# Experts in blocks of 128 rows: one expert for each half of a 256-row tile, 68 tiles in place of 71

## The chip, the cores and the metric

The kernel runs on one core of one Trainium2 chip. The metric is the device time of one execution in microseconds. Before the change it was 2069.06 us, the median of 3 runs (2068.91 to 2072.56). One more execution was recorded by the profiler: it took 2070.82 us, and the span from its first to its last instruction is 2069.0 us. All rows below are of that execution.

A core has five engines with an instruction queue each: TensorE (PE, matrix products), VectorE (DVE), ScalarE (ACT), GpSimd (POOL) and SyncE (SP, which here only issues DMA transfers). In the profile, PE is the matmuls, PEld their weight loads, and a "q" behind a name (PEldq, SPq) marks what an engine's sequencer does itself: register arithmetic, loads of a value from memory, waits, issuing of DMAs.

## The reference

The whole is two layers of gated cross-attention, each followed by a feed-forward network, on x of 32 batches x 256 rows x 256. The change is in the first feed-forward network, a mixture of 8 experts of which each row goes to 2:

```python
# x: (32, 256, 256) -> xf: 8192 rows of 256; w1, w3: (8, 256, 352), w2: (8, 352, 256)
scores = softmax(xf @ w_router.T)
expert_weights, expert_indices = top_k(scores, 2)
h = silu(einsum('td,edh->eth', xf, w1)) * einsum('td,edh->eth', xf, w3)
y = einsum('eth,ehd->etd', h, w2)
sel = take_along_axis(swapaxes(y, 0, 1), expert_indices[:, :, None], axis=1)
out = sum(expert_weights[:, :, None] * sel, axis=1)
```

The reference computes every expert for every row and picks two; the kernel computes only the two that are picked.

## The kernel before

Four stages follow each other, with a barrier between them: attention_first (with the router), experts, attention_second, ternary_ffn. Constants: P = 128 partitions, B = 32 batches, N = 256 rows, D = 256, KC = D / P = 2 pieces of the contraction, NT = N / P = 2, 8 experts (E), hidden width 352, in three chunks CH of 128, 128 and 96.

**Sending.** In attention_first GpSimd writes each row with an indirect DMA to two places of the DRAM tensor `sent_rows`. Every expert has a room of its own there (ROOM rows), filled from its start. The number of rows of an expert is only known at the end.

**Tables.** At the start of `experts`, VectorE works out from the counts how many blocks of ROWS rows each expert needs, and from that, for each tile, its expert (`owner`) and the first row of its block in `sent_rows` (`row`). The rounded-up sum can't be over 71 tiles of 256 rows, and always all 71 are computed; those beyond the last block read zeros from a spare region. Meanwhile SP writes a block of zeros behind each expert's last row (L1863, 8 DMAs), as the last block of an expert is not full.

**Tiles.** All 71 tiles are written out, without a loop. For one tile:

- SP reads the tile's row number into a register (L1873) and loads the 256 rows to `e_xe` (L1876), four tiles ahead of use. In the end it stores the result rows (L1880).
- PE turns the rows with four transposes (L2027, `turn_tile`) to `e_ps_t`; ACT rounds them to bf16 (`e_xt_hi`, L1915), DVE keeps the rest (`e_xt_lo`, L1997).
- `up`, for each of the three chunks: PE forms x @ w1 and x @ w3 into the two halves of `e_ps_ab`. The weights are the stationary operand, the 256 rows the moving one, and each product is a sum over 2 pieces x 3 terms (high with high, low with high, high with low), so 3 x 2 x 6 = 36 matmuls of 256 columns. ACT applies silu (L1920), DVE multiplies (L2003), POOL takes the low part (L1904).
- `down`: for each 128 rows, h is the stationary operand and w2 the moving one, 9 matmuls of 256 columns, 18 in all, into `e_ps_y`. ACT scales by the router's weight (L1927).

All matmuls of `up` and `down` are recorded at one line, L2020, that of the helper `product`.

Of the kernel before, what the change touches and what calls it, by code (L numbers as in the profile page):

```python
# [14 lines left out]
ALU = mybir.AluOpType  # L15
ACT = mybir.ActivationFunctionType
F32 = mybir.dt.float32
# [3 lines left out]
P = 128  # L21
# [102 lines left out]
E_ALL = 8  # L124
HIDE = 352
PIECE = E_ALL * 3 * D // 2
ROWS = 256
ROOM = B * N + ROWS
SPARE = 7 * ROWS
TILES = 2 * B * N // ROWS + E_ALL - 1  # L130
WIDE = 272

class Shared:

    def __init__(self, nc, ctx, sem):
        def sb(name, shape, dt=F32):
            return ctx.enter_context(nc.sbuf_tensor("k_" + name, shape, dt))

        E = E_ALL  # L140
        self.ident = sb("ident", [P, P])
        self.bases = sb("bases", [P, E])
        self.ends = sb("ends", [P, E])
        self.tri = sb("tri", [P, E, E])
        self.iota = sb("iota", [P, TILES])
        self.starts = sb("starts", [P, TILES])
        self.ones = sb("ones", [P, P], BF16)
        self.seen = sb("seen", [P, E], BF16)
        self.zeros = sb("zeros", [P, ROWS // P, WIDE])
        self.xn = sb("xn", [P, 2, NT, WIDE])  # L150
        self.slot = sb("slot", [P, 2, NT, 2], mybir.dt.int32)
        self.w_f = [sb(f"w_f{i}", [P, PIECE]) for i in range(2)]
        self.w1, self.w3 = [[sb(f"{n}_{part}", [P, KC, E, HIDE], BF16) for part in ("hi", "lo")] for n in ("w1", "w3")]
        self.flat = [[w[:, :, :, :].rearrange("p a b c -> p (a b c)") for w in ws] for ws in (self.w1, self.w3)]
        self.s_w = [sem(f"k_w{i}") for i in range(2)]
        self.s_hi = sem("k_hi")
        self.s_low = sem("k_low")
        self.s_tables = sem("k_tables")
        self.s_spare = sem("k_spare")
        self.s_slots = [sem(f"k_slots{i}") for i in range(2)]  # L160
        self.sent = [[[sem(f"k_sent{k}{t}{i}") for i in range(2)] for t in range(NT)] for k in range(2)]
# [1614 lines left out]
def experts(nc, sem, sh, slots, sent, back_rows, places):  # L1776
# [8 lines left out]
    with ExitStack() as ctx:  # L1785
        def sb(name, shape, dt):
            return ctx.enter_context(nc.sbuf_tensor("e_" + name, shape, dt))
# [15 lines left out]
        need = sb("need", [P, E], F32)  # L1803
        partial = sb("partial", [P, E, E], F32)
        upto = sb("upto", [P, E], F32)
        after = sb("after", [1, TILES, E], F32)
        owner_f = sb("owner_f", [1, TILES], F32)
        owner = sb("owner", [1, TILES], I32)
        skip = sb("skip", [P, E], F32)
        skipped = sb("skipped", [1, TILES, E], F32)  # L1810
        row_f = sb("row_f", [1, TILES], F32)
        row = sb("row", [1, TILES], I32)
        beyond = sb("beyond", [P, SLOTS, E], F32)
        shift = sb("shift", [P, SLOTS], F32)
        placed = sb("placed", [P, B, NT, 2], I32)
# [36 lines left out]
        def block_of(first):  # L1852

            return sent[bass.ds(first, ROWS), :].rearrange("(t p) d -> p t d", p=P)
# [3 lines left out]
        @block.sync  # L1858
        def _(sp):
            s_tab.wait(sp, once, "padding")  # L1860
            for e in range(E):
                at = sp.value_load(padding[0:1, e:e + 1], min_val=0, max_val=E * ROOM - ROWS)
                sp.dma_start(block_of(at), zeros[:, :, :]).then_inc(s_pad, 16)  # L1863
            s_tab.wait(sp, once, "row")
            sp.wait_ge(sh.s_spare, 16 * (SPARE // ROWS))
            sp.wait_ge(s_pad, 16 * E)
            for k in range(2):
                for t in range(NT):
                    for par in range(2):
                        sp.wait_ge(sh.sent[k][t][par], 16 * (B // 2))  # L1870

            def load(b):
                at = sp.value_load(row[0:1, b.n:b.n + 1], min_val=0, max_val=E * ROOM + SPARE - ROWS)  # L1873
                if b.n >= 4:
                    my.wait(sp, b.back(4), "y1")
                sp.dma_start(xe[:, b.n % 4, :, :], block_of(at)).then_inc(e_ld[b.n % 4], 16)  # L1876

            def store(b):
                my.wait(sp, b, "y1")
                sp.dma_start(back_rows[b.n * ROWS:(b.n + 1) * ROWS, :].rearrange("(t p) d -> p t d", p=P),  # L1880
                             yo[:, b.par, :, :]).then_inc(o_st[b.par], 16)

            for b in tiles[0:4]:
                load(b)
            for par in range(2):
                sp.wait_ge(sh.s_slots[par], 16 * (B // 2))
            sp.dma_start(slot_i[:, :, :], slots.rearrange("b p k -> p b k")).then_inc(s_slot, 16)
            for b in tiles:
                store(b)
                if b.n + 4 < TILES:  # L1890
                    load(tiles[b.n + 4])
            for p in range(2):
                sp.wait_ge(o_st[p], 16 * len(tiles[p::2]))
            s_tab.wait(sp, once, "places")
            sp.dma_start(places.rearrange("b p k -> p b k"), placed[:, :, :, :].rearrange("p b t k -> p b (t k)")).then_inc(s_place, 16)
            sp.wait_ge(s_place, 16)
# [45 lines left out]
        def _(dve):  # L1942
            def tables():
                done = once

                def then(ins, step):
# [10 lines left out]
                then(nc.vector.tensor_tensor(partial[:, :, :], tri[:, :, :], need[:, :].unsqueeze(1).to_broadcast([P, E, E]),  # L1957
                                             ALU.mult), "partial")
                then(nc.vector.tensor_reduce(upto[:, :], partial[:, :, :], AX_X, ALU.add), "upto")
                then(nc.vector.tensor_tensor(after[:, :, :], iota[0:1, :].unsqueeze(2).to_broadcast([1, TILES, E]),  # L1960
                                             upto[0:1, :].unsqueeze(1).to_broadcast([1, TILES, E]), ALU.is_ge), "after")
                then(nc.vector.tensor_reduce(owner_f[:, :], after[:, :, :], AX_X, ALU.add), "owner_f")
                then(nc.vector.tensor_scalar(owner[:, :], owner_f[:, :], E - 1.0, None, ALU.min), "owner")
                then(nc.vector.tensor_scalar(skip[:, :], need[:, :], -float(ROWS), float(ROOM), ALU.mult, ALU.add), "skip")
                then(nc.vector.tensor_tensor(skipped[:, :, :], after[:, :, :], skip[0:1, :].unsqueeze(1).to_broadcast([1, TILES, E]),
                                             ALU.mult), "skipped")
                then(nc.vector.tensor_reduce(row_f[:, :], skipped[:, :, :], AX_X, ALU.add), "row_f")
                then(nc.vector.tensor_tensor(row_f[:, :], row_f[:, :], starts[0:1, :], ALU.add), "row_s")
# [47 lines left out]
        def _(pe):  # L2016
# [16 lines left out]
            pe.wait_ge(sh.s_low, 4)  # L2033

            def turn_tile(b):
                pe.wait_ge(e_ld[b.n % 4], 16 * (b.n // 4 + 1))
                ua.wait(pe, b.back(2), "hi")
                uv.wait(pe, b.back(2), "lo")
                turn(ps_t[:, b.par, :], xe[:, b.n % 4, :, :]).then_inc(ue.sem, 1)

            def up(b, c, at, k, e):
                ua.wait(pe, b, "hi")
                uv.wait(pe, b, "lo")
                mh.wait(pe, b.back(1), f"h{c}")
                for i, (hi, lo) in enumerate((w1, w3)):
                    last = product(ps_ab[0:k, c, i * N:(i + 1) * N],
                                   [(w[:, kc, bass.ds(e, 1), at:at + k].rearrange("p o k -> p (o k)"), x[:, b.par, kc, :])
                                    for kc in range(KC) for w, x in ((hi, xt_hi), (hi, xt_lo), (lo, xt_hi))])
                last.then_inc(me.sem, 1)

            def down(b, e):
                mg.wait(pe, b, f"lo{C - 1}")
                my.wait(pe, b.back(2), "y1")
                for t in range(NT):
                    tok = slice(t * P, (t + 1) * P)
                    last = product(ps_y[:, b.par, t * D:(t + 1) * D],
                                   [(hh[0:k, b.par, c, tok], w[0:k, bass.ds(e, 1), c, :].rearrange("p o d -> p (o d)"))
                                    for c, _at, k in CH for hh, w in ((h_hi, w2[0]), (h_hi, w2[1]), (h_lo, w2[0]))])
                last.then_inc(md.sem, 1)

# [1 line left out]
            turn_tile(tiles[1])  # L2062
            before = None
            for b in tiles:
                e = pe.value_load(owner[0:1, b.n:b.n + 1], min_val=0, max_val=E - 1)  # L2065
                for c, at, k in CH:
                    up(b, c, at, k, e)
                    if c == 0 and 0 < b.n < TILES - 1:
                        turn_tile(tiles[b.n + 1])
                if b.n == 1:  # L2070
                    pe.wait_ge(sh.s_low, 6)
                if b.n:
                    down(tiles[b.n - 1], before)
                before = e
# [477 lines left out]
def program(nc, a, out):  # L2552
    with ExitStack() as ctx:
# [5 lines left out]

        x1, x2, x3 = [scratch(name, (B, N, D)) for name in ("x1_rows", "x2_rows", "x3_rows")]  # L2560
        sent = scratch("sent_rows", (E_ALL * ROOM + SPARE, WIDE))
        back_rows = scratch("back_rows", (TILES * ROWS, D))
        places = scratch("places", (B, P, 2 * NT), mybir.dt.int32)
        slots = scratch("slots", (B, P, 2 * NT), mybir.dt.int32)
        with ExitStack() as both:
# [7 lines left out]
def layouts(inputs):  # L2573
# [17 lines left out]
    def wide(v):  # L2591
# [28 lines left out]
        "bases": wide(ROOM * np.arange(E_ALL, dtype=f)),  # L2620
        "ends": wide(ROOM * np.arange(1, E_ALL + 1, dtype=f)),
        "tri": wide(np.tril(np.ones((E_ALL, E_ALL), f)).reshape(-1)),
        "iota": wide(np.arange(TILES, dtype=f)), "starts": wide(ROWS * np.arange(TILES, dtype=f)),
        "below": np.triu(np.ones((P, P), f), 1),
        "numbers": np.ascontiguousarray(np.broadcast_to(np.arange(8, dtype=f), (P, 8))),
        "router": rows(np.asarray(inputs["L0_ffn_w_router"]).T),
# [24 lines left out]
```

## Time and profile before

| | us |
|---|---|
| median of 3 runs | 2069.06 |
| the profiled execution | 2070.82 |
| its span | 2069.0 |
| PE busy, matmuls x16125 | 1767.2 (85%) |
| PEld busy | 1468.5 (71%) |
| DVE busy | 1457.9 (70%) |
| ACT busy | 1434.5 (69%) |
| POOL busy | 1018.3 (49%) |

The shares are means over four stages with different limits. The expert stage lies between some 596 and 1066 us. A matmul's record of 0.27 us includes its way through the array; how far apart two of them start tells the pace. The slices of the page cut the span into 40 equal parts with the busy share in tenths, 9 being 90% or more.

### The profile page before, as it was taken

How to read it: one execution, taken by the hardware profiler on the slowest of the kernel's cores; microseconds unless marked ns; L12 is line 12 of the kernel's file. 1: busy time of each engine (PE TensorE's matmuls, PEld its weight loads, DVE VectorE, ACT ScalarE, POOL GpSimd, SP SyncE). 2: the span in 40 equal slices, each digit the busy share in tenths (PEclk: the TensorE clock that was granted, in tenths of full speed). 3: DMA queues.
4: the chain of work that ended last, by engine and by line, in shares of the span. 5: the costliest groups of instructions: out<-in, count | busy, mean ns of one | idle time of the engine just before them, and what ended most of it. 6: DMA issues, size and time to landing. Idle time of an engine off the chain costs nothing. (4 is left out here: it accounts for less than half of the span.)

```text
span 2069.0 us, 52285 instructions
## 1 busy us (share of the span) xinstructions
PE 1767.2 (85%) x16125; PEld 1468.5 (71%) x16125; DVE 1457.9 (70%) x4237; ACT 1434.5 (69%) x2754; POOL 1018.3 (49%) x1358
## 2 busy tenths in 40 slices
PE   4889999999629999999953999999999277888876
PEld 2667777777519999999952788888887166666665
DVE  5888999998433333333314899999897499999995
ACT  5888999999324444444422777777776199999997
POOL 3356777777522222222227777777771033333332
PEclk8989999999759999999985999999999689999999
DMA  4515333332232222222234455555551212111121
GB/s 162 163 48 163 122 113 118 116 115 94 90 94 75 91 86 90 86 85 86 89 69 94 103 120 111 119 111 119 111 119 47 77 42 72 61 61 61 61 66 46
DMA packets 190845, 194.23 MB, mean 94 GB/s; under 512 B 33344, under 2 KB 180416, under 8 KB 189696
## 3 DMA queue, kind: packets, MB, share of 16 engines
q1 hardware_dynamic: 166144, 157.94, 25.3%
q0 software_dynamic: 24576, 34.62, 8.2%
q8 instruction: 78, 1.28, 0.3%
q14 instruction: 47, 0.39, 0.1%
HBM read 118.20 MB, written 74.30 MB: 93 GB/s over the span
## 5 line engine op out<-in xcount | busy, mean ns | idle before, releaser
L1904 POOL TENSOR_TENSOR e_h_lo<-e_h 128x256 bf16<-128x256 f32 (+1 forms) x213 | 130.2, 612 | 340.1 <-DVE e_h L2003 340.1
L2003 DVE TENSOR_TENSOR e_h<-e_s,e_ps_ab 128x256 f32<-128x256 f32 (+1 forms) x213 | 89.3, 420 | 289.6 <-ACT e_s L1920 289.6
L2020 PE MATMUL e_ps_ab<-e_xt_hi,k_w_hi 128*128 128x256 bf16 (+1 forms) x852 | 233.1, 274 | 0.1
L2020 PE MATMUL e_ps_ab<-e_xt_hi,k_w_lo 128*128 128x256 bf16 (+1 forms) x852 | 232.9, 273 | 0.0
L2020 PE MATMUL e_ps_ab<-e_xt_lo,k_w_hi 128*128 128x256 bf16 (+1 forms) x852 | 232.8, 273 | 0.0
L1920 ACT ACTIVATE e_s<-e_ps_ab 128x256 f32<-128x256 f32 (+1 forms) x213 | 81.5, 383 | 151.5 <-PE e_ps_ab L2020 151.5
L1927 ACT ACTIVATE e_yo<-e_ps_y,e_xe 128x256 f32<-128x256 f32 x142 | 59.6, 471 | 112.6 <-PE e_ps_y L2020 112.6
L2209 POOL TENSOR_TENSOR f_y<-f_y,f_tmp 128x510 f32<-128x510 f32 x32 | 40.6, 1269 | 181.2 <-DVE f_y L2351 181.2
L2476 PE MATMUL f_ps_h<-f_qh,f_w_q 128*128 128x256 bf16 x512 | 121.5, 279 | 9.3 <-DVE f_y L2378 3.4
L2476 PE MATMUL f_ps_h<-f_ql,f_w_q 128*128 128x256 bf16 x512 | 121.5, 279 | 0.0
L1286 POOL DMA_INDIRECT a_xa<-back_rows,a_where x64 | 109.2, 1706 | 16.6 <-issue 16.6
L2020 PE MATMUL e_ps_y<-e_w_hi,e_h 128*128 (+1 forms) x426 | 116.4, 273 | 0.0
L2020 PE MATMUL e_ps_y<-e_w_hi,e_h_lo 128*128 (+1 forms) x426 | 115.9, 272 | 0.0
L2020 PE MATMUL e_ps_y<-e_w_lo,e_h 128*128 (+1 forms) x426 | 115.7, 272 | 0.0
L1260 POOL DMA_INDIRECT a_xa<-back_rows,a_where x64 | 100.8, 1574 | 15.9 <-issue 15.9
L2020 PEld LDWEIGHTS e_ps_ab<-e_xt_hi,k_w_hi 128*128 (+1 forms) x852 | 90.6, 106 | 7.2 <-issue 0.5
L2020 PEld LDWEIGHTS e_ps_ab<-e_xt_lo,k_w_hi 128*128 (+1 forms) x852 | 90.8, 107 | 6.8
L2020 PEld LDWEIGHTS e_ps_ab<-e_xt_hi,k_w_lo 128*128 (+1 forms) x852 | 90.6, 106 | 6.9
L448 POOL DMA_INDIRECT sent_rows<-k_xn,k_slot x64 | 66.7, 1042 | 20.2 <-issue 20.2
L477 POOL DMA_INDIRECT sent_rows<-k_xn,k_slot x64 | 67.2, 1050 | 18.2 <-issue 18.2
L1292 POOL TENSOR_TENSOR a_xl<-a_xt,a_xh 128x512 bf16<-128x512 f32 x32 | 37.5, 1171 | 68.3 <-ACT a_xh L1350 68.3
L848 PE MATMUL a_ps_b<-a_wo,a_ot 128*128 128x256 f32 x256 | 69.0, 418 | 0.1
(441 smaller groups left out, 6697.3 us busy)
## 6 DMA issues: line engine op xcount, KB each, us to landing
e_xe<-sent_rows SPq DMA_DIRECT2D x71, 272.0 KB, 2.9
back_rows<-e_yo SPq DMA_DIRECT2D x71, 256.0 KB, 2.1
x_rows<-a_x SPq DMA_DIRECT2D x64, 256.0 KB, 4.5
a_xa<-in_x SPq DMA_DIRECT2D x32, 256.0 KB, 4.8
a_xt<-in_xT SPq DMA_DIRECT2D x32, 256.0 KB, 4.6
a_xr<-in_x SPq DMA_DIRECT2D x32, 256.0 KB, 4.5
a_xa<-x_rows SPq DMA_DIRECT2D x32, 256.0 KB, 3.2
x_rows<-a_xa SPq DMA_DIRECT2D x32, 256.0 KB
```

Source lines behind the costliest of these rows:

```text
L448: nc.gpsimd.indirect_dma_start(sent[:, :], bass.IndirectOffsetOnAxis(ap=slot[:, b.par, t, 0:1], axis=0), e_xn[:, b.par, t, :], None).then_ ...
L477: nc.gpsimd.indirect_dma_start(sent[:, :], bass.IndirectOffsetOnAxis(ap=slot[:, b.par, t, 1:2], axis=0), e_xn[:, b.par, t, :], None).then_ ...
L848: last = nc.tensor.matmul(dst, l, r, start=(n == 0), stop=(n == len(terms) - 1))
L1260: nc.gpsimd.indirect_dma_start(xa[:, b.par, t, :], None, y_rows[:, :], bass.IndirectOffsetOnAxis(ap=where[:, b.par, 2 * t + 0:2 * t + 1], ...
L1286: nc.gpsimd.indirect_dma_start(xa[:, b.par, t, :], None, y_rows[:, :], bass.IndirectOffsetOnAxis(ap=where[:, b.par, 2 * t + 1:2 * t + 2], ...
L1904: nc.gpsimd.tensor_tensor(h_lo[0:k, b.par, c, :], h[0:k, b.par, c, :], h_hi[0:k, b.par, c, :], ALU.subtract).then_inc(mg.sem, 1)
L1920: nc.scalar.activation(s[0:k, c, :], ps_ab[0:k, c, 0:N], ACT.Silu).then_inc(ma.sem, 1)
L1927: nc.scalar.activation(yo[:, b.par, t, :], ps_y[:, b.par, t * D:(t + 1) * D], ACT.Copy, scale=xe[:, b.n % 4, t, D:D + 1]).then_inc(my.sem, 1)
L2003: nc.vector.tensor_tensor(h[0:k, b.par, c, :], s[0:k, c, :], ps_ab[0:k, c, N:2 * N], ALU.mult).then_inc(mh.sem, 1)
L2020: last = nc.tensor.matmul(to, left, right, start=(i == 0), stop=(i == len(terms) - 1))
L2209: nc.gpsimd.tensor_tensor(y[:, 0:2, 0:N - 1], y[:, 0:2, 0:N - 1], tmp[:, 0:2, 0:N - 1], ALU.add).then_inc(gp3.sem, 1)
L2476: last = nc.tensor.matmul(dst, l, r, start=(n == 0), stop=(n == len(terms) - 1))
```

## The change

A block is now 128 rows, so each expert's rows are rounded up to 128 and not to 256. The sum can't be over 136 blocks. Two blocks that follow each other form a tile of 256 rows, 68 tiles, and each half of a tile has its own expert and its own place in `sent_rows`. What works on a whole tile (turning, rounding, silu, the product, storing) is as before. Two DMAs load a tile's rows, each with a row number of its own. In `up` each weight meets 128 rows at a time, as the halves may differ in their expert; the same in `down`, where the halves had been separate already.

```diff
-ROWS = 256
-ROOM = B * N + ROWS
-SPARE = 7 * ROWS
-TILES = 2 * B * N // ROWS + E_ALL - 1
+ROWS = 128
+ROOM = B * N + 2 * ROWS
+SPARE = E_ALL * ROWS
+BLOCKS = 2 * B * N // ROWS + E_ALL
+PER = N // ROWS
+TILES = BLOCKS // PER
...
             def load(b):
-                at = sp.value_load(row[0:1, b.n:b.n + 1], min_val=0, max_val=E * ROOM + SPARE - ROWS)
                 if b.n >= 4:
                     my.wait(sp, b.back(4), "y1")
-                sp.dma_start(xe[:, b.n % 4, :, :], block_of(at)).then_inc(e_ld[b.n % 4], 16)
+                for t in range(PER):
+                    at = sp.value_load(row[0:1, PER * b.n + t:PER * b.n + t + 1], min_val=0, max_val=E * ROOM + SPARE - ROWS)
+                    sp.dma_start(xe[:, b.n % 4, t:t + 1, :], block_of(at)).then_inc(e_ld[b.n % 4], 16)
...
-                then(nc.vector.tensor_tensor(after[:, :, :], iota[0:1, :].unsqueeze(2).to_broadcast([1, TILES, E]),
-                                             upto[0:1, :].unsqueeze(1).to_broadcast([1, TILES, E]), ALU.is_ge), "after")
+                then(nc.vector.tensor_tensor(after[:, :, :], iota[0:1, :].unsqueeze(2).to_broadcast([1, BLOCKS, E]),
+                                             upto[0:1, :].unsqueeze(1).to_broadcast([1, BLOCKS, E]), ALU.is_ge), "after")
...
             def turn_tile(b):
-                pe.wait_ge(e_ld[b.n % 4], 16 * (b.n // 4 + 1))
+                pe.wait_ge(e_ld[b.n % 4], 16 * PER * (b.n // 4 + 1))
...
                 for i, (hi, lo) in enumerate((w1, w3)):
-                    last = product(ps_ab[0:k, c, i * N:(i + 1) * N],
-                                   [(w[:, kc, bass.ds(e, 1), at:at + k].rearrange("p o k -> p (o k)"), x[:, b.par, kc, :])
-                                    for kc in range(KC) for w, x in ((hi, xt_hi), (hi, xt_lo), (lo, xt_hi))])
+                    for t in range(PER):
+                        tok = slice(t * ROWS, (t + 1) * ROWS)
+                        last = product(ps_ab[0:k, c, i * N + t * ROWS:i * N + (t + 1) * ROWS],
+                                       [(w[:, kc, bass.ds(e[t], 1), at:at + k].rearrange("p o k -> p (o k)"), x[:, b.par, kc, tok])
+                                        for kc in range(KC) for w, x in ((hi, xt_hi), (hi, xt_lo), (lo, xt_hi))])
                 last.then_inc(me.sem, 1)
...
-                                   [(hh[0:k, b.par, c, tok], w[0:k, bass.ds(e, 1), c, :].rearrange("p o d -> p (o d)"))
+                                   [(hh[0:k, b.par, c, tok], w[0:k, bass.ds(e[t], 1), c, :].rearrange("p o d -> p (o d)"))
...
-                e = pe.value_load(owner[0:1, b.n:b.n + 1], min_val=0, max_val=E - 1)
+                e = [pe.value_load(owner[0:1, PER * b.n + t:PER * b.n + t + 1], min_val=0, max_val=E - 1) for t in range(PER)]
```

How this moves instructions on PE, at the begin of a tile's `up`. Before, from the load of the expert's number to the second weight piece (REGISTER_ALU and ISA behind L2020 are register instructions; a MATMUL row stands for the weight load and the matmul, `e_ps_ab<-e_xt_hi,k_w_hi 128x256` is output, inputs and 256 columns):

```order
L2065 TENSOR_LOAD e_owner
L2065 ISA x2
L2020 ISA [waits e_mh,e_uv,e_ua]
L2020 MATMUL e_ps_ab<-e_xt_hi,k_w_hi 128x256
L2020 MATMUL e_ps_ab<-e_xt_lo,k_w_hi 128x256
L2020 REGISTER_ALU
L2020 MATMUL e_ps_ab<-e_xt_hi,k_w_lo 128x256
L2020 ISA
```

The same place on PE in the changed kernel, where line 2065 is now 2070 and line 2020 is 2023:

```order
L2070 TENSOR_LOAD e_owner
L2070 ISA x2
L2070 TENSOR_LOAD e_owner
L2070 ISA x2
L2023 ISA [waits e_mh,e_uv,e_ua]
L2023 MATMUL e_ps_ab<-e_xt_hi,k_w_hi 128x128
L2023 MATMUL e_ps_ab<-e_xt_lo,k_w_hi 128x128
L2023 REGISTER_ALU
L2023 MATMUL e_ps_ab<-e_xt_hi,k_w_lo 128x128
L2023 ISA
```

A second load stands ahead of `up`. A group of three matmuls has two register instructions as before, but 128 columns in place of 256, and there are 24 groups in place of 12.

In `down`, on PE, at the step from the first to the second 128 rows (the third group of one, the first of the other; `e_h` and `e_h_lo` are h, `e_w_hi` and `e_w_lo` are w2). Before:

```order
L2020 ISA
L2020 MATMUL e_ps_y<-e_w_hi,e_h 128x256
L2020 REGISTER_ALU
L2020 MATMUL e_ps_y<-e_w_lo,e_h 128x256
L2020 MATMUL e_ps_y<-e_w_hi,e_h_lo 128x256
L2020 MATMUL e_ps_y<-e_w_hi,e_h 128x256
L2020 MATMUL e_ps_y<-e_w_lo,e_h 128x256
L2020 MATMUL e_ps_y<-e_w_hi,e_h_lo 128x256
```

In the changed kernel:

```order
L2023 ISA
L2023 MATMUL e_ps_y<-e_w_hi,e_h 128x256
L2023 REGISTER_ALU
L2023 MATMUL e_ps_y<-e_w_lo,e_h 128x256
L2023 MATMUL e_ps_y<-e_w_hi,e_h_lo 128x256
L2023 ISA
L2023 MATMUL e_ps_y<-e_w_hi,e_h 128x256
L2023 REGISTER_ALU
L2023 MATMUL e_ps_y<-e_w_lo,e_h 128x256
L2023 MATMUL e_ps_y<-e_w_hi,e_h_lo 128x256
```

Before, the second 128 rows had no register instructions; now they have the same as the first. Over a whole tile PE has 42 REGISTER_ALU and 18 ISA at this line in place of 21 and 9, and 72 matmuls of 128 columns in place of 36 of 256.

## Rows read from the trace of the kernel before

**Rows 1.** The page's 40 slices: PE's busy tenths.
```profile
PE   4889999999629999999953999999999277888876
```

**Rows 2.** Stretches: busy us (count) of five engines, clock, DMA share.
```profile
614.40:617.60 3.20, 3.18 (x16) 2.25 (x17) 0.69 (x1) 2.26 (x3) 0.00 (x0) 0.50 0.83 58
618.00:1065.00 447.00, 447.00 (x4092) 412.10 (x4090) 140.91 (x287) 181.09 (x421) 130.23 (x213) 1.00 0.28 84
1750.00:1850.00 100.00, 80.67 (x680) 67.99 (x679) 97.18 (x281) 100.00 (x172) 37.46 (x41) 1.00 0.20 63
```

**Rows 3.** Waits, 620 to 1060: who for whom, us, times, longest.
```profile
POOL e_h_lo L1904 <- DVE e_h L2003: 313.3, 209, 4.5
```

**Rows 4.** PE's timeline: start, us, line, names, shapes, count.
```profile
801.82 0.27 PE L2020 MATMUL e_ps_y<-e_w_hi,e_h 128*128 x1
...
808.16 0.27 PE L2020 MATMUL e_ps_y<-e_w_hi,e_h 128*128 x1
```

**Rows 5.** Line 2020: ns min/median/max, first and last start us.
```profile
L2020 PEldq ALU_OP  x1491: 32/32/36, 614.4 to 1063.8; - x187
...
L2020 PEldq FUSED_REGOPS  x639: 46/46/51, 614.3 to 1063.6; - x160
...
L2020 PE MATMUL e_ps_y<-e_w_hi,e_h_lo x426: 271/272/273, 624.5 to 1065.2; 128*128 x142
```

**Rows 6.** The load of one tile's expert, line 2065, from 801.8 to 803.
```profile
L2065 PEldq TENSOR_LOAD <-e_owner x1: 298/298/298, 801.8 to 801.8; - x1
...
L2065 PEldq SEQ_ASSERT  x1: 18/18/18, 802.4 to 802.4; - x1
```

**Rows 7.** Short matmuls in the attention stages: timeline, line 1578, timeline.
```profile
1255.58 0.50 PEld L1578 LDWEIGHTS a_ps_a<-a_identb,a_qx 128*96 128x96 bf16 x8 [0.41 <-issue]
...
1255.59 0.65 PE L1578 MATMUL a_ps_a<-a_identb,a_qx 128*96 128x128 bf16 x8
...
L1578 PEld LDWEIGHTS a_ps_a<-a_identb,a_qx x8: 119/123/123, 1255.6 to 1256.0; 128*96 128x96 bf16 x8
L1578 PE MATMUL a_ps_a<-a_identb,a_qx x8: 219/219/257, 1255.6 to 1256.0; 128*96 128x128 bf16 x8
...
412.70 0.17 PE L881 MATMUL a_ps_c<-a_base_part,k_ones 128*128 128x16 bf16 x1
412.73 0.17 PE L882 MATMUL a_ps_c<-a_both,k_ones 128*128 128x8 bf16 x1
```

**Rows 8.** Line 2020's steps, 802.58 to 803.45 and 614.3 to 615.05.
```profile
L2020 PEldq ALU_OP  x6: 32/32/32, 802.7 to 803.4; - x6
L2020 PEldq FUSED_REGOPS  x2: 46/46/46, 802.6 to 802.8; - x2
...
L2020 PEldq ALU_OP  x5: 32/32/36, 614.4 to 615.0; - x5
L2020 PEldq FUSED_REGOPS  x2: 51/51/51, 614.3 to 614.6; - x2
```

**Rows 9.** Semaphore waits of PE's sequencer in one tile, line 57.
```profile
L57 PEldq EVENT_SEMAPHORE  x5: 51/51/51, 802.5 to 806.2; - x5
```

**Rows 10.** PE's timeline at the stage's start.
```profile
614.61 0.42 PE L2020 MATMUL e_ps_ab<-e_xt_lo,k_w_hi 128*128 128x256 bf16 x1
614.82 0.42 PE L2020 MATMUL e_ps_ab<-e_xt_hi,k_w_lo 128*128 128x256 bf16 x1
```

**Rows 11.** SP's queue at the stage's start, and line 1876's landing times.
```profile
597.00 8.76 SPq L1863 DMA_DIRECT2D sent_rows<-k_zeros  x8
608.65 3.83 SPq L1876 DMA_DIRECT2D e_xe<-sent_rows  x4
...
DMA to landing us min/median/max: 2.6/2.9/3.9
```

**Rows 12.** DVE's timeline: the first long and the last table operation.
```profile
596.96 0.74 DVE L1960 TENSOR_TENSOR e_after<-k_iota,e_upto 1x568 f32<-1x568 f32 x1
...
600.73 0.18 DVE L1969 CAST e_row<-e_row_f 1x71 int32<-1x71 f32 x1
```

More of the change, by code:

```diff
@@ L144, in __init__ @@
         self.tri = sb("tri", [P, E, E])
-        self.iota = sb("iota", [P, TILES])
-        self.starts = sb("starts", [P, TILES])
+        self.iota = sb("iota", [P, BLOCKS])
+        self.starts = sb("starts", [P, BLOCKS])
         self.ones = sb("ones", [P, P], BF16)
@@ L1805, in experts @@
         upto = sb("upto", [P, E], F32)
-        after = sb("after", [1, TILES, E], F32)
-        owner_f = sb("owner_f", [1, TILES], F32)
-        owner = sb("owner", [1, TILES], I32)
+        after = sb("after", [1, BLOCKS, E], F32)
+        owner_f = sb("owner_f", [1, BLOCKS], F32)
+        owner = sb("owner", [1, BLOCKS], I32)
         skip = sb("skip", [P, E], F32)
-        skipped = sb("skipped", [1, TILES, E], F32)
-        row_f = sb("row_f", [1, TILES], F32)
-        row = sb("row", [1, TILES], I32)
+        skipped = sb("skipped", [1, BLOCKS, E], F32)
+        row_f = sb("row_f", [1, BLOCKS], F32)
+        row = sb("row", [1, BLOCKS], I32)
         beyond = sb("beyond", [P, SLOTS, E], F32)
@@ L1872, in load @@
             def load(b):
-                at = sp.value_load(row[0:1, b.n:b.n + 1], min_val=0, max_val=E * ROOM + SPARE - ROWS)
                 if b.n >= 4:
                     my.wait(sp, b.back(4), "y1")
-                sp.dma_start(xe[:, b.n % 4, :, :], block_of(at)).then_inc(e_ld[b.n % 4], 16)
+                for t in range(PER):
+                    at = sp.value_load(row[0:1, PER * b.n + t:PER * b.n + t + 1], min_val=0, max_val=E * ROOM + SPARE - ROWS)
+                    sp.dma_start(xe[:, b.n % 4, t:t + 1, :], block_of(at)).then_inc(e_ld[b.n % 4], 16)
             def store(b):
                 my.wait(sp, b, "y1")
-                sp.dma_start(back_rows[b.n * ROWS:(b.n + 1) * ROWS, :].rearrange("(t p) d -> p t d", p=P),
+                sp.dma_start(back_rows[b.n * N:(b.n + 1) * N, :].rearrange("(t p) d -> p t d", p=P),
                              yo[:, b.par, :, :]).then_inc(o_st[b.par], 16)
@@ L1964, in tables @@
                 then(nc.vector.tensor_scalar(skip[:, :], need[:, :], -float(ROWS), float(ROOM), ALU.mult, ALU.add), "skip")
-                then(nc.vector.tensor_tensor(skipped[:, :, :], after[:, :, :], skip[0:1, :].unsqueeze(1).to_broadcast([1, TILES, E]),
+                then(nc.vector.tensor_tensor(skipped[:, :, :], after[:, :, :], skip[0:1, :].unsqueeze(1).to_broadcast([1, BLOCKS, E]),
                                              ALU.mult), "skipped")
@@ L2561, in program @@
         sent = scratch("sent_rows", (E_ALL * ROOM + SPARE, WIDE))
-        back_rows = scratch("back_rows", (TILES * ROWS, D))
+        back_rows = scratch("back_rows", (BLOCKS * ROWS, D))
         places = scratch("places", (B, P, 2 * NT), mybir.dt.int32)
@@ L2622, in layouts @@
         "tri": wide(np.tril(np.ones((E_ALL, E_ALL), f)).reshape(-1)),
-        "iota": wide(np.arange(TILES, dtype=f)), "starts": wide(ROWS * np.arange(TILES, dtype=f)),
+        "iota": wide(np.arange(BLOCKS, dtype=f)), "starts": wide(ROWS * np.arange(BLOCKS, dtype=f)),
         "below": np.triu(np.ones((P, P), f), 1),
```

## The prediction

> **What bounds the kernel now.** I read the page's slices first, for a long flat stretch: from slice 13 to 20 PE is at 9 in every slice [rows 1]. That is the expert stage, 51.7 us a slice. The table by stretches then gives its state: from 618 to 1065 us PE is busy for 447.00 of 447.00 us at a granted clock of 1.00, DVE for 141, ACT for 181, POOL for 130, and the DMA share is 0.28 [rows 2]. So the array sets the pace and everything else has half its time free. The waits say the same: five pairs are listed in the stage, POOL for DVE with 313.3 us the longest, the others ACT's and DVE's, and none is a wait of PE [rows 3].
>
> 4092 matmuls in those 447 us are one each 0.109 us. The timeline gives the tile: the first matmul of `down` stands at 801.82 and again at 808.16, 6.34 us [rows 4]. It adds up: 36 matmuls of `up`, 18 of `down` and 4 transposes, 58 x 0.109 = 6.33. The stage runs from the first `up` at 614.4 to the last matmul of `down` (1065.2, and 0.27 for itself): 451.1 us [rows 5].
>
> Last, what PE's sequencer does beside the matmuls, since a tile's expert is only known at run time and the addresses of its weights are worked out there. It issued 1491 ALU_OP and 639 FUSED_REGOPS at L2020 [rows 5], which is 21 and 9 for each of 71 tiles, 30 register steps a tile, and one load of the expert's number. These cost nothing visible now, as they run ahead of the array: the load for a tile starts at 801.8, when the array begins the previous tile's `down` [rows 4, 6].
>
> **What the change does to the array's work.** 71 tiles become 68. Alone, that is 3 x 6.34 = 19.0 us less. `down` keeps its 18 matmuls of 256 columns. Each 256-column matmul of `up` becomes two of 128 columns with a weight load each: 72 pairs in place of 36, the same columns. No run of bf16 128-column matmuls with 128-wide weights stands in this trace. The nearest are the eight transposes at L1578, 96-wide weights, 128 columns: eight matmuls in 0.65 us, the last one taking 0.219, so 0.43/7 = 0.062 us apart; their eight weight loads take 0.50 us with 0.123 for the last, so 0.054 apart [rows 7]. Half of 0.109 is 0.0545, so the load is hidden there too although one alone is recorded at 0.123. The array's part of a tile is thus 72 x 0.0545 to 0.062, plus 18 x 0.109 = 1.96, plus 4 x 0.109 = 0.43: between 6.3 and 6.9 us, and I take 0.056, 6.4 us. At this pace the change would gain.
>
> **What it does to the sequencer.** This is the term that decides. The order of instructions shows that each group of three matmuls brings two register steps, whatever its columns. `up` goes from 12 groups to 24, `down` from 3 groups with steps (the second half of the rows reused the first's addresses) to 6, as each half now has its own expert. That is 48 + 12 = 60 steps a tile in place of 30, and two expert loads in place of one.
>
> What does a step cost when nothing holds it back? Behind the expert load the sequencer has to catch up, and there it can be seen free. From 802.6 to 803.4 it issues six ALU_OP and two FUSED_REGOPS: 0.8 us for seven gaps. At the very start, with an empty queue, five and two from 614.3 to 615.0: 0.7 for six. Together 1.5/13 = 0.115 us a step, three times the 32 or 46 ns that a step itself is recorded with [rows 8]. In the first of them eleven pairs of weight load and matmul went out between the steps (by the order), 1.6 a gap; after the change it is 94 pairs to 60 steps, 1.6 again, so the price carries over without a term for the pairs. Expert load: 801.8 to the first step at 802.6, 0.8 us with a semaphore wait in it; the second, without one, 0.65 (the last part of a load is recorded at 802.4) [rows 6, 8]. Of the five semaphore waits of a tile, recorded at 51 ns [rows 9], one is in the load's 0.8; four are left, and as their own price can't be read I take a step's, 0.115: 0.45 together.
>
> Sequencer per tile before: 30 x 0.115 + 0.8 + 0.45 = 4.7, under 6.34, hence hidden. After: 60 x 0.115 = 6.9, plus 1.45, plus 0.45 = 8.8 us. That is above the array's 6.4, so the sequencer becomes the bound and the array waits 2.4 us in each tile. Could the queue between them hide it? No: a lead evens out a tile, not an average. During `down` (12 steps, 1.4 us, against 1.96 of array) it leads by 0.5, and the two loads of 1.45 use that up.
>
> **The sum.** The first tile has only `up`: 48 x 0.115 + waits = 5.9, and until some 617.6 the clock is 0.50, the matmuls 0.21 apart [rows 2, 10], so say 6.4. Then 67 periods x 8.8 = 589.6, and the last `down` 18 x 0.109 = 2.0. Stage: 598.0 against 451.1, +146.9.
>
> Ahead of the stage: SP loads rows for tile 0 and 1 before the first `up` can start (PE turns both). Four row loads are issued in 3.83 us, and the last one takes some 0.4 of it, so one each 1.1 us; they land in 2.9 [rows 11]. Now tile 1 is complete with the fourth, not the second: +2.3 us at most. The eight padding DMAs before them halve in size; their issue is 8.76 us for 8, not bytes, so only the wait for the last one's landing can shrink; the row loads start 2.9 us after the last padding's issue ends (605.76, 608.65), and that is the most it could give. I take +2 for both, with -0.5 and +2.3 as ends. The tables on DVE grow from 568 to 1088 elements: four operations of 0.74, at most 0.74 x 520/568 = 0.7 more each, +2.7; they end at 600.9 now, and the row loads start at 608.65 behind the padding: hidden, with 7 us of cover [rows 11, 12]. In the stage SP has per tile two row loads of 1.1 and a store of the like in 8.8 us, and loads four tiles ahead: no term. ACT, DVE and POOL do per tile what they did. The spare zeros, sent early in the first attention stage, are eight small transfers for seven: no term.
>
> The profiled execution took 2070.8 us (span 2069.0). 2070.8 + 146.9 + 2 = 2219.7. It stood 1.8 over the median of the runs, 2069.06, so the median to expect is 2218.
>
> How sure is 0.115? The ends of the two stretches are printed to 0.1 us, 1.5 +- 0.14 over 13 gaps, +-0.011; 60 steps and 67 tiles make that +-44 us. If the second load overlaps the first, 67 x 0.65 = 44 less. So this case by itself spans some 2170 to 2262.
>
> **A rule against the change.** The burst of eight at L1578 shows 0.062 us at most [rows 7]. The Trainium skill, "TensorE: Matmul & The Clock Gate", section "Back-to-back issue gap", states that in a stream of weight load and matmul both set the spacing, and that 128 columns sustain about 81 ns. By it, as an estimate, the array's tile would be 72 x 0.081 + 1.96 + 0.43 = 8.2 us and, were the sequencer free, the time some 2178. The trace doesn't bear this out so far, but eight in a row is short.
>
> **Rivals.**
> - The array stays the bound and the change gains. It needs the register steps to overlap in the new order, as their recorded 32 and 46 ns would allow. Then 67 x 6.4 + 4.0 + 1.6 (low clock) + 2.0 = 436.4, -14.7, +2: about 2056; with 0.062 a matmul 2085. The point of decision: a period of 6.6 us breaks even, that is (6.6 - 1.9)/60 = 0.078 us a step. Against it: 0.115 in both stretches where the sequencer was free.
> - The weight load sets the pace in a long stream. If loads stood end to end at what one is recorded with, 0.10 on average in this stage (412.10 us for 4090) and 0.123 for the 96-wide at L1578 [rows 2, 7], `up` would take 48 x 0.10 + 24 x 0.123 = 7.8 and a tile 10.1: 67 x 10.1 + 8 + 2 - 451.1 + 2 = +238, some 2307. It passes the sequencer from (8.8 - 2.4)/72 = 0.089 a matmul. Against it: 0.054 for loads of 0.123. With a load half hidden, 0.08 a matmul, and a free sequencer it would be 67 x 8.2 + 6 + 2 - 451.1 + 2 = +108, 2177.
> - The pairs come on top of the steps. Where steps are absent, two small matmuls, each with its load, start 0.03 apart (L881, 412.70, and L882, 412.73) [rows 7]; 94 x 0.03 = 2.8 more a tile, 11.6, +188: about 2405. Against: the mix in the free stretch was the same.
> - The clock drops, as the array is no longer full. At 1.2 GHz, 0.21 for 256 columns [rows 10], a tile takes (36 + 18 + 4) x 0.21 = 12.2: 67 x 12.2 + 11.5 - 451.1 + 2 = +380, some 2450. After the change the array waits 2.4 of 8.8 us. Against the rival: from 1750 to 1850 us PE is not busy throughout either, 80.67 of 100 us, and the clock there is 1.00 [rows 2].
>
> **How the numbers follow.** Sequencer bound 0.80; array bound 0.07, of which 0.01 within the band of no change and 0.01 slower; weight loads 0.05 (0.02 fully in line, 0.03 half hidden with the steps overlapping); pairs on top 0.05; clock 0.03. Time: 2218. Range 2170 to 2262, the first case's own, which with the lower part of the second rival holds 8 in 10. A difference under 0.2% (4 us) can't be told from none: faster 0.05, same 0.01, slower 0.94.
>
> **What would show it.** Right: PE's register steps at 42 and 18 a tile, 0.11 to 0.12 us apart everywhere, a tile period near 8.8, idle PE of some 2 us a tile with no semaphore behind it ("issue"), clock 1.00, weight loads still hidden. Wrong: a period near 6.4 (steps overlap), matmuls 0.08 or more apart inside a group of three (loads), clock 0.50 in the stage, or PE waiting for rows.

## The result, and the profile after

| | before | after |
|---|---|---|
| median, lowest to highest (8 runs each) | 2072.47 (2068.91 to 2078.13) us | 2247.27 (2244.79 to 2253.64) us |
| the profiled execution, its span | 2070.82, 2069.0 us | 2245.01, 2243.2 us |
| expert stage, first `up` to the end of the last `down` | 614.4 to 1065.4: 451.0 us | 617.3 to 1245.7: 628.4 us |
| one tile | 6.34 us | 9.25 us |

The ratio is 1.085, with a 95% interval of 1.083 to 1.087: the change makes the kernel 8.5% slower. 2218 us was forecast, 29 us (1.3%) too low and inside the range of 2170 to 2262. Of the 29 us, 3.4 are no part of the change: the forecast stood on 2069.06 us for the kernel before, and over these 8 runs it is 2072.47.

First the page's slices of the changed kernel, for [rows 1]; a slice is now 56.1 us and the expert stage fills slices 12 to 22.

```profile
PE   4889999997199999999999279999999737888786
...
DVE  5888999995322222222222179999999569999996
```

PE still shows a 9 in the whole stage, and this is where the page misleads: a 9 is anything from 90%. The table by stretches (busy us and count of PE, PEld, DVE, ACT, POOL, then clock, DMA share, GB/s), which answers [rows 2], says more:

```profile
617.30:620.00 2.70, 2.70 (x26) 2.69 (x27) 0.69 (x1) 1.28 (x1) 0.00 (x0) 0.50 0.62 113
620.00:1240.00 620.00, 567.44 (x6307) 476.01 (x6304) 135.01 (x274) 172.23 (x401) 123.46 (x202) 1.00 0.20 59
```

PE is busy for 567 of 620 us where it had no gap before, at the same clock of 1.00, and DVE, ACT, POOL and the DMA share all went down. Nobody else became the bound. A record of a matmul also lasts 0.22 us while the next starts 0.06 later, so that busy time hides a wait of up to some 0.16 us: the idle time of 53 us in 67 tiles, 0.8 us a tile, is only a part of what the array loses.

The waits from 640 to 1240 us (who for whom, us, times, longest), where [rows 3] listed no wait of PE:

```profile
POOL e_h_lo L1907 <- DVE e_h L2006: 480.5, 194, 4.5
...
PEld e_ps_ab L2023 <- issue: 80.8, 152, 1.1
PE e_ps_ab L2023 <- issue: 48.7, 65, 0.9
```

The two new ones are waits for "issue": no semaphore and no transfer stands behind them. The view of line 2023 (`product`, 2020 before) gives what PE's sequencer does, in answer to [rows 5]: ns min/median/max, first and last start.

```profile
L2023 PEldq ALU_OP  x2856: 32/32/36, 617.3 to 1244.5; - x191
...
L2023 PEldq FUSED_REGOPS  x1224: 46/46/56, 617.2 to 1244.4; - x175
...
  issue: 134.2, 225
```

2856 and 1224 are 42 and 18 steps for each of 68 tiles, the forecast 60. And the timeline of PE, around the end of one `down` and the start of the next `up` (start, us, line, names, shapes, count, idle before):

```profile
797.71 0.28 PE L2023 MATMUL e_ps_y<-e_w_hi,e_h 128*128 x1
...
799.60 0.27 PE L2023 MATMUL e_ps_y<-e_w_hi,e_h_lo 96*128 x1
800.59 0.23 PE L2023 MATMUL e_ps_ab<-e_xt_hi,k_w_hi 128*128 128x128 bf16 x1 [0.71 <-issue]
800.65 0.22 PE L2023 MATMUL e_ps_ab<-e_xt_lo,k_w_hi 128*128 128x128 bf16 x1
800.71 0.22 PE L2023 MATMUL e_ps_ab<-e_xt_hi,k_w_lo 128*128 128x128 bf16 x1
800.96 0.23 PE L2023 MATMUL e_ps_ab<-e_xt_hi,k_w_hi 128*128 128x128 bf16 x1
...
801.20 0.23 PE L2023 MATMUL e_ps_ab<-e_xt_hi,k_w_hi 128*128 128x128 bf16 x1
...
801.43 0.23 PE L2023 MATMUL e_ps_ab<-e_xt_hi,k_w_hi 128*128 128x128 bf16 x1
...
806.97 0.28 PE L2023 MATMUL e_ps_y<-e_w_hi,e_h 128*128 x1
```

Three things stand in it. Inside a group of three, matmuls start 0.06 us apart, as the array can. From one group to the next it is 0.24 us, two register steps, in place of 3 x 0.06 (the first group, behind the hole, takes 0.37). And behind `down` there is a hole of 0.99 us (799.60 to 800.59), in which the sequencer reads the two experts. From `down` to `down` it is 9.26 us in this tile (797.71 to 806.97), for [rows 4].

The two loads themselves are recorded as before [rows 6]:

```profile
L2070 PEldq TENSOR_LOAD <-e_owner x136: 295/297/494, 615.5 to 1234.5; - x136
```

Last the stage's start, SP's queue, for [rows 11]:

```profile
599.47 8.40 SPq L1865 DMA_DIRECT2D sent_rows<-k_zeros  x8
610.11 8.01 SPq L1879 DMA_DIRECT2D e_xe<-sent_rows  x8
```

and the tables on DVE, for [rows 12]:

```profile
599.44 1.28 DVE L1963 TENSOR_TENSOR e_after<-k_iota,e_upto 1x1088 f32<-1x1088 f32 x1
...
605.46 0.22 DVE L1972 CAST e_row<-e_row_f 1x136 int32<-1x136 f32 x1
```

They end at 605.7, ahead of the row loads at 610.11.

### The profile page after: what moved, and what is told of

The parts are those of the page before. It is cut to its first block and busy times, and to the rows that moved or that the text cites. A ratio compares the mean times of both kernels' runs of the same rounds, so it can differ in the third digit from the quotient of the medians.

```text
span 2243.2 us, 59276 instructions
## 1 busy us (share of the span) xinstructions
PE 1888.3 (84%) x18399; PEld 1535.5 (68%) x18399; DVE 1455.6 (65%) x4225; ACT 1424.9 (64%) x2736; POOL 1011.4 (45%) x1349
## 5 line engine op out<-in xcount | busy, mean ns | idle before, releaser
L2023 PE MATMUL e_ps_ab<-e_xt_hi,k_w_hi 128*128 128x128 bf16 (+1 forms) x1632 | 356.8, 227 | 53.1 <-issue 49.4
L1907 POOL TENSOR_TENSOR e_h_lo<-e_h 128x256 bf16<-128x256 f32 (+1 forms) x204 | 124.7, 611 | 523.3 <-DVE e_h L2006 523.3
L2023 PE MATMUL e_ps_ab<-e_xt_hi,k_w_lo 128*128 128x128 bf16 (+1 forms) x1632 | 348.8, 220 | 0.0
L2023 PE MATMUL e_ps_ab<-e_xt_lo,k_w_hi 128*128 128x128 bf16 (+1 forms) x1632 | 346.9, 219 | 0.0
L2023 PEld LDWEIGHTS e_ps_ab<-e_xt_hi,k_w_hi 128*128 (+1 forms) x1632 | 169.9, 104 | 114.7 <-issue 84.5
L2023 PEld LDWEIGHTS e_ps_ab<-e_xt_hi,k_w_lo 128*128 (+1 forms) x1632 | 170.9, 105 | 4.3
L2023 PEld LDWEIGHTS e_ps_ab<-e_xt_lo,k_w_hi 128*128 (+1 forms) x1632 | 173.1, 106 | 0.7
L2023 PE MATMUL e_ps_y<-e_w_hi,e_h_lo 128*128 (+1 forms) x408 | 111.0, 272 | 0.0
L2023 PE MATMUL e_ps_y<-e_w_lo,e_h 128*128 (+1 forms) x408 | 110.7, 271 | 0.0
L2510 PE MATMUL f_ps_p<-f_ident,f_zm 128*128 128x128 f32 x256 | 34.9, 279 | 38.5 <-ACT f_zm L2247 38.5
```

What stands on the lines that cost most here:

```text
L1907: nc.gpsimd.tensor_tensor(h_lo[0:k, b.par, c, :], h[0:k, b.par, c, :], h_hi[0:k, b.par, c, :], ALU.subtract).then_inc(mg.sem, 1)
L2023: last = nc.tensor.matmul(to, left, right, start=(i == 0), stop=(i == len(terms) - 1))
```

## The experiments

All start from the changed kernel. The theory: PE's sequencer sets the period by its register steps, expert loads and waits, and the array follows. The rivals, of those forecast: the array's own pace for 128 columns, and weight loads that are no longer hidden.

**Without steps and loads.** This kernel leaves out the choice of the experts: the halves of every tile take experts 0 and 1.

```diff
-                e = [pe.value_load(owner[0:1, PER * b.n + t:PER * b.n + t + 1], ...) for t in range(PER)]
+                e = [0, 1]
```

> The changed kernel with two constant experts (0 and 1) for the halves of every tile: no expert loads and no register steps on PE, the same 94 pairs of weight load and matmul a tile. If the register steps and loads on PE's sequencer set the pace of the changed kernel (period 9.25 us a tile there), the array sets it here: 72 x 0.055 + 22 x 0.109 = 6.4 us a tile, the stage some 436 us and the run about 2055 to 2065 us. If the 128-column weight loads set the pace, the period stays at 8.2 us or more and the run above 2170 us. If the clock were the cause, the granted clock in the stage would be below 1.00; in the changed kernel it is 1.00, so this is all but out.

Measured: 2055.49 us (3 runs), ratio 0.994 [0.991, 0.997]; a tile takes 6.44 us. The stretch from 640 to 1040, and its timeline:

```profile
640.00:1040.00 400.00, 400.00 (x5849) 385.90 (x5847) 125.67 (x255) 160.44 (x373) 114.02 (x186) 1.00 0.29 86
...
799.97 0.22 PE L2023 MATMUL e_ps_ab<-e_xt_lo,k_w_hi 128*128 128x128 bf16 x1
800.03 0.22 PE L2023 MATMUL e_ps_ab<-e_xt_hi,k_w_lo 128*128 128x128 bf16 x1
800.08 0.22 PE L2023 MATMUL e_ps_ab<-e_xt_hi,k_w_hi 128*128 128x128 bf16 x1
...
800.59 0.22 PE L2023 MATMUL e_ps_ab<-e_xt_hi,k_w_hi 128*128 128x128 bf16 x1
```

All 94 matmuls of a tile are still there, with all weight loads, and the array has no gap. From 799.97 to 800.59 are 11 gaps, 0.056 us each; the tile gives the same, (6.44 - 22 x 0.109)/72 = 0.056. So the array's pace and the weight loads are out as causes, and the 6.4 us that the prediction took for the array is the measured 6.44. The Trainium skill, "TensorE: Matmul & The Clock Gate", section "Back-to-back issue gap", gives about 81 ns a matmul as what 128 columns sustain in a stream of load and matmul; this run doesn't agree, with 0.056 us held for the whole stage. In this run the change is worth 13.5 us (2069.02 beside it).

**The same steps, fewer matmuls.** `up` without one of its three terms: 24 pairs of weight load and matmul fewer in a tile, all 60 steps still there.

```diff
-       for kc in range(KC) for w, x in ((hi, xt_hi), (hi, xt_lo), (lo, xt_hi))])
+       for kc in range(KC) for w, x in ((hi, xt_hi), (lo, xt_hi))])
```

> The changed kernel without the product of the weights' high part with the rows' low part in up: 48 pairs in up in place of 72, each with its weight load, but the same 48 register steps and two expert loads. Steps set the pace: period stays 9.1 to 9.25 us, run 2237 to 2250 us. Weight loads set the pace: 24 loads of some 0.1 us fewer, period near 6.9, run near 2085 us. Pairs come on top of the steps with 0.03 us each: period 8.5, run near 2197 us.

Measured: 2238.12 us (2 runs), 1.082 [1.078, 1.086]; 9.21 us a tile. A quarter of the array's matmuls is gone and 0.04 us of 9.25 went with them. Pairs don't come on top of the steps.

**Fewer steps, the same matmuls.** A constant expert, and with it a constant address, for the second half of the rows in the w3 product only, and then in the w1 product too.

```diff
-       [(w[:, kc, bass.ds(e[t], 1), at:at + k]...
+       [(w[:, kc, bass.ds(e[t] if i * t == 0 else 1, 1), at:at + k]...     48 steps
+       [(w[:, kc, bass.ds(e[t] if t == 0 else 1, 1), at:at + k]...         36 steps
```

> The changed kernel with a constant expert for the second half of the rows in the product with w3 only: 48 register steps a tile in place of 60, two expert loads and 94 pairs as before. With a step at 0.1235 us (the changed kernel's 9.25 less 1.4 for two loads and 0.44 for four waits, over 60), the period is 1.84 + 48 x 0.1235 = 7.8 us, run 2247 - 68 x 1.48 = 2146 us. Weight loads or pairs: unchanged, 2247 us.

> The changed kernel with a constant expert for the second half of the rows in all of up: 36 register steps a tile, two expert loads and 94 pairs. Sequencer: 1.84 + 36 x 0.1235 = 6.3 us a tile, just under the array's 6.4, so the array is the bound again or nearly: period 6.4 to 6.6, run 2055 to 2070 us. Weight loads or pairs: unchanged, 2247 us.

Measured: 2145.47 us (2 runs), 1.037 [1.033, 1.041], 7.85 us a tile with 48 steps; 2073.52 us (8 runs), 1.003 [1.002, 1.004], 6.71 us a tile with 36. So 12 steps are worth 1.40 us, 0.117 each, from 60 to 48, and 1.14 from 48 to 36, where the array at 6.44 takes over. The view of line 2023 with 36 steps:

```profile
L2023 PEldq ALU_OP  x1632: 32/32/36, 612.0 to 1069.0; - x182
...
L2023 PEldq FUSED_REGOPS  x816: 46/46/56, 611.9 to 1068.9; - x164
...
  issue: 22.5, 69
```

Steps, loads and waits come to about 6.4 us by then, near the array's 6.44, and the two expert loads (1.40 us with the wait behind them) stand in one piece. When the sequencer starts them, only 11 or 12 matmuls of `down` are left, 1.2 to 1.3 us of work, and the array stands still for 0.3 us at nearly every tile (22.5 us, 69 times). So where both bounds are near each other, the time can be above either. It need not be: `up` with 256 columns, below, has the same 36 steps and two loads, but 17 matmuls are left at its loads, and its array has no gap.

**One more expert load**, whose value nobody uses.

```diff
+                third = pe.value_load(owner[0:1, PER * b.n:PER * b.n + 1], min_val=0, max_val=E - 1)
```

> The changed kernel with a third expert load per tile on PE's sequencer, whose value nothing uses. If the sequencer is the bound and a load stands in line, each costs what two loads are apart in the changed kernel's trace, 0.65 us: period 9.9, run 2247 + 68 x 0.65 = 2291 us. If the loads hide in the queue's lead or in the array's time, the run stays at 2247 us.

Measured: 2291.04 us (2 runs), 1.107 [1.105, 1.110]; 9.91 us a tile, 0.66 more. The view of the added line shows the one load of each tile:

```profile
L2071 PEldq TENSOR_LOAD <-e_owner x68: 296/302/313, 616.0 to 1278.8; - x68
L2071 PEldq FUSED_REGOPS  x68: 146/146/146, 616.3 to 1279.1; - x68
L2071 PEldq SEQ_ASSERT  x68: 18/18/18, 616.5 to 1279.3; - x68
```

0.30, 0.15 and 0.02 are 0.47 us recorded, and 0.66 us paid: with loads as with steps, the records don't show the whole price.

**`up` with 256 columns again**, one expert for both halves there; `down`, the loads and the 68 tiles as changed.

```diff
-       for t in range(PER):
-           last = product(ps_ab[0:k, c, i * N + t * ROWS:i * N + (t + 1) * ROWS], [... e[t] ... x[:, b.par, kc, tok])
+       last = product(ps_ab[0:k, c, i * N:(i + 1) * N], [... e[0] ... x[:, b.par, kc, :])
```

> The changed kernel with up undone: each weight meets all 256 rows in one matmul, with the first half's expert (the second half's expert is left out in up). Two loads, 36 register steps, 58 pairs a tile. Sequencer 1.84 + 36 x 0.12 = 6.2 us, array 58 x 0.109 = 6.33: period 6.34 to 6.7 us, run 2069 - 3 x 6.34 + 68 x (0 to 0.36) = 2050 to 2074 us. If the halves' own DMAs or the larger tables were what costs, it would stay well above.

Measured: 2052.18 us (2 runs), 0.992 [0.989, 0.995]; 6.34 us a tile, PE busy for 400.00 us from 640 to 1040, the stage 431.7 us. The three tiles fewer are worth 19.3 us of stage here (451.0 - 431.7), the 19.0 of the prediction. The loss sits wholly in `up`'s 24 groups.

**Both, in one kernel.** An expert's rows are cut in whole blocks of 256, and at most one of 128 is left over. So 64 tiles can hold 256 rows of one expert each and run as before, and only four tiles take two odd blocks of 128 in the changed form. The tables get a second part for the odd blocks. In one version the four mixed tiles stand last, in the other they are the 14th, 31st, 48th and 65th, so that each is followed by tiles in which the sequencer can win its lead back.

```diff
+                if i < WHOLE:
+                    e = [pe.value_load(owner[0:1, i:i + 1], min_val=0, max_val=E - 1)] * PER
+                else:
+                    s_tab.wait(pe, once, "late")
+                    k = PER * (i - WHOLE)
+                    e = [pe.value_load(late_owner[0:1, k + t:k + t + 1], min_val=0, max_val=E - 1) for t in range(PER)]
...
+                    if ORDER[b.n] < WHOLE:
+                        last = product(ps_ab[0:k, c, i * N:(i + 1) * N], [... e[0] ... x[:, b.par, kc, :]) ...
+                        continue
```

> Only the odd blocks of experts (at most 8, four tiles) share a tile with another expert; the other 64 tiles hold 256 rows of one expert, with matmuls of 256 columns and one load, as before the change. The four mixed tiles stand at the end of the stage, with the changed kernel's code. By the sequencer theory 64 x 6.34 + 4 x 9.25 = 442.8 us against 71 x 6.34 = 450.1: 7.3 us less than the kernel before, 2062 where that is at 2069. If something else of the change costs (row loads by halves, padding, tables), it would show as a time above the kernel before.

> The same as the kernel with the mixed tiles last, but each of the four mixed tiles stands among whole ones (14th, 31st, 48th, 65th). The sequencer enters a mixed tile some 1.8 us ahead of the array and regains the lead in the next whole tile, where it has 1.2 us or more to spare, so a mixed tile should cost 9.25 - 1.8 or less: 64 x 6.34 + 4 x 7.5 = 435.8, 14 us under the kernel before and 7 under the other order. If a lead does not carry from tile to tile, the two orders take the same.

Measured: 2058.83 us (6 runs), 0.995 [0.993, 0.997] with the mixed tiles last; 2056.55 us (6 runs), 0.994 [0.993, 0.996] with them spread. Both beat the kernel before (2069.78 us beside them, 11 runs), by 11.0 and 13.2 us where 7.3 and 14 were expected, and the change by some 190. From one tile's transposes to the next, mixed tiles that stand last take 6.56, 8.53 and 9.23 us, the first of the four under cover of the lead; spread, each costs about 1.5 us over two tiles (6.50 + 7.69 in place of 2 x 6.34) and not 2.9. The stages are 442.4 and 437.5 us. The two versions' intervals overlap, so that the spread order is better is shown by the stage of one execution each, and not by the times. All four mixed tiles of the spread version lie in the stretch from 640 to 1040 (their first loads start at 697, 807, 916 and 1025), and their 1.5 us each don't show as idle time of PE, as the records overlap:

```profile
640.00:1040.00 400.00, 399.88 (x3750) 367.79 (x3749) 131.19 (x265) 160.64 (x373) 115.88 (x188) 1.00 0.28 86
```

Its gain is 4 us short of that of the kernel with 256 columns in `up` (17.6 us, 2069.78 - 2052.18). The stage is 5.8 us longer than there (437.5, 431.7), which is four mixed tiles at 1.5 us. In both versions the padding issue also starts late, at 602.95 and 601.92 us; why was not looked into.

## Why the prediction was right, and what it mis-sized

- **The bound moves to the sequencer**: right. 60 steps and two loads a tile, idle time with "issue" behind it, and the tile falls with every step taken out (9.25, 7.85, 6.71 us at 60, 48, 36) and not with the matmuls (9.21 with 24 fewer). The lead is as forecast too: when the sequencer starts the two loads (799.08 in the tile shown), 5 matmuls of `down` are left, 0.5 us. The idle time of PE isn't: some 2 us a tile were forecast and the profile records 0.8, as its records of matmuls overlap.
- **The array's 6.4 us, weight loads hidden**: right, 6.44 in the run without steps, 0.056 us a pair.
- **Clock 1.00**: right, 1.00 from 620 to 1240 us, although the array waits by short gaps. With fewer pairs it is a little less, 0.99 from 640 to 1040.
- **The pairs need no term of their own**: right. Rival "pairs on top" (11.6 us a tile) is out, as are the array bound, the weight loads in line and the clock.
- **The step's price, 0.115 us: this is the term that was mis-sized.** The period was forecast as 8.8 us and is 9.25; 67 x 0.45 = 30 us, and the stage is 628.4 us in place of 598.0.

Where the 0.45 us sit can be told from the starts of the single records of PE's sequencer, which the trace keeps in ns. Between one ALU_OP and the next step there are 0.112 or 0.113 us at least, behind a FUSED_REGOPS 0.124 or 0.125; two loads take 1.40 with the wait behind them, the other four waits 0.44. 1.40 + 42 x 0.1125 + 18 x 0.1245 + 0.44 = 8.81: each price of the prediction was right for itself, as the least. But not all gaps are at their least. In 65 tiles, 467 gaps behind a step are longer than that by over 0.012 us: 7.2 a tile, longer by 0.02 to 0.17 us each, 0.44 us a tile together. The seven gaps from 802.6 from which the price was read [rows 8] had none of them: the longest was 0.134 us. So "0.11 to 0.12 us apart everywhere", a sign that the prediction set for itself, did not come: one gap in eight is longer. The other kernels have the same rest:

| | steps ALU_OP + FUSED_REGOPS | least prices, us | tile, us | rest |
|---|---|---|---|---|
| changed kernel | 42 + 18 | 8.81 | 9.25 | 0.44 |
| fewer pairs | 42 + 18 | 8.81 | 9.21 | 0.40 |
| third load (0.64) | 42 + 18 | 9.45 | 9.91 | 0.46 |
| 48 steps | 30 + 18 | 7.46 | 7.85 | 0.39 |

The long gaps come evenly along the sequencer's own records (steps, loads and waits, without the matmuls). With the long gaps behind loads and waits counted too, the distance from one to the next is 8 or 9 of these records in most cases, in every kernel:

| | own records a tile | distances of 8 or 9 records | most common distances in all PE instructions, with matmuls and weight loads |
|---|---|---|---|
| changed kernel | 71 | 367 of 472 | 31 to 33 |
| fewer pairs | 71 | 308 of 441 | 24 to 26 |
| third load | 74 | 362 of 506 | 31 to 33 |
| 48 steps | 59 | 322 of 411 | 32, and 43 to 45 |

In the changed kernel they fall on the same eight places of a tile, and with 24 pairs fewer they stay on these same eight places; with 48 steps, or a third load, they move on from tile to tile. So they follow the count of what the sequencer does itself, and not the number of matmuls between. In the trace before, two gaps of 0.246 and 0.206 us stand in the tile from 801.84, but there the sequencer is also held up by the array (some 1.2 us ahead of each load), and the two can't be told apart. What makes the long gaps was not tested and stays open.

- **The stage's start, +2 us**: the sum was near for another reason. The first `up` stands 2.9 us later (617.3 for 614.4), but the padding issue stands 2.5 us later already (599.47 for [rows 11]'s 597.00), and over the six other kernels with this start it stands anywhere from 593.2 to 598.4. Of the change itself there is only what lies between padding and first `up`: 17.8 us in place of 17.4, and 16.9 to 18.4 in those six. Three parts make that 0.4. The row loads start 1.0 us earlier behind the start of the padding issue. They need 0.8 us more until PE turns tile 1. And from there to the first `up` it is 1.74 us in place of 1.18, since the second expert load stands in line there (0.91 without loads, 2.43 with three). For this last part the prediction had no term: its sum ahead of the stage counts SP's queue and not PE's sequencer. Of the +2, 0.4 was due; that the first `up` stands 2.9 us later, so near to 2, is luck.
- **Tables on DVE hidden**: right [rows 12].
- **Nothing changes behind the stage**: 997.5 us from the end of `down` to the span's end, for 1003.6 before. In the six other kernels that start from the change it is 997.1 to 1001.7. 6.1 us less, in one execution of each, which nothing here explains.

By the profiled executions: 177.4 + 2.9 - 6.1 = 174.2 us, 2070.8 to 2245.0. The forecast for it was 2219.7; the difference of 25.3 is 30.4 of the stage, 0.9 of its start less the 6.1 behind it.

## What to carry to other kernels

Where addresses are worked out at run time, count the sequencer's instructions against the array's time in each tile: here a group of three matmuls brings two register steps of 0.12 us, whatever its columns, so halving the columns doubles the sequencer's work and leaves the array's as it was. A price read from a stretch of seven free gaps can miss what comes once in eight or nine; take it from as long a stretch as there is, or add for it. And where a finer grain pays only for the remainder, give it to the remainder: four mixed tiles of 68 brought most of the gain and nearly none of the loss.

## What the runs showed of the hardware

- A register step recorded with 32 ns (ALU_OP) or 46 ns (FUSED_REGOPS) holds PE's sequencer for 112 or 124 ns, with one or two pairs of weight load and matmul issued within that time at next to no cost (24 pairs fewer a tile: 0.04 us).
- Reading a value to a register for an address costs 0.64 to 0.66 us of the sequencer, of which 0.47 are recorded.
- About one gap of PE's sequencer in eight or nine of its own records is longer, by 0.06 us on average (7.2 a tile in the changed kernel), whether one or two pairs of weight load and matmul stand at a step; this had not been expected.
- 128 x 128 weights and 128 columns of bf16 run at 0.056 us a pair for a whole stage, though one weight load is recorded with 0.096 to 0.098 us (96-wide: 0.119 to 0.123).
